# One phase for merging the heads and routing, a DRAM region per expert, results scattered to token order, and stages without loops

## What was changed

The batches of the attention and the rounds of the experts are written out instead of looped. `merge_heads` and `route` become `merge_and_route`, which goes batch by batch: the affinities of a batch are turned into a choice and into positions at once, and its eight tiles of rows are placed. The positions no longer depend on the counts of all experts, since each expert has a region of 4096 rows in `sorted_in`; they are summed up in PSUM by matmuls (region start, rank in the tile, counts of earlier tiles). The regions are filled with zeros by 24 DMAs during the attention. A row now has 129 elements, the last one the number of its token. Normalizing `y` and scaling the rows for the experts move from VectorE and GpSimd to ScalarE, adding to `X` from GpSimd to VectorE. The expert tile is loaded from an address in `tile_row`, and its result is scattered by an indirect DMA to the row of its token in `rows_out`, padding rows to places of their own. The combining reads `rows_out` by four plain DMAs. The softmax sums of half the batches are inverted as 128 x 256 instead of 64 x 512 elements, and the heads of a batch are waited for one batch at a time.

```diff
 def inverted_sums(io, p):
-    return io["inv_sums"][2 * H * p:2 * H * (p + 1), :].rearrange("h (c s) -> (h c) s", c=2)
+    return io["inv_sums"][2 * H * p:2 * H * (p + 1), :].rearrange("h (c s) -> (h c) s", c=SPLIT)
+SPLIT = 4
...
+TOKENS = T * P
+SPARE = E0 * P
+FILLS = 24
+FILL = (E0 * TOKENS + SPARE) * (D + 1) // (P * FILLS)
+assert FILL * P * FILLS == (E0 * TOKENS + SPARE) * (D + 1)
...
+        def batches(body):
+            for b in range(B):
+                body(b, b == B - 1)
...
+            def fill_regions(n):
+                sp.dma_start(io["sorted_in"].rearrange("r d -> (r d)").rearrange("(n p f) -> n p f", p=P, f=FILL)[n], zeros[:, :]
+                             ).then_inc(s_fill, 16)
...
                         max_rows(b * G + g + 1, (g + 1) % G)
+                    if 2 * (b * G + g) < FILLS:
+                        fill_regions(2 * (b * G + g))
+                        fill_regions(2 * (b * G + g) + 1)
...
+def merge_and_route(nc, io, keep):
...
             sp.dma_start(sums[:, :], softmax_sums(io, 1)).then_inc(s_sums, 16)
+            load_heads(0)
+            load_inverted(0)
             sp.dma_start(Wo[:, :], io["l0_w"][:, 5, :]).then_inc(s_w, 16)
+            load_heads(1)
+            load_inverted(1)
             sp.dma_start(C[:, :], io["centroids"]).then_inc(s_w, 16)
...
+            for b in range(B):
+                pool.wait_ge(s_pos, b + 1)
+                pool.wait_ge(s_xh, TB * (b + 1))
+                for t in range(TB * b, TB * (b + 1)):
+                    pool.indirect_dma_start(io["sorted_in"], bass.IndirectOffsetOnAxis(ap=pos[:, t:t + 1], axis=0),
+                                            XH[:, t, :], None).then_inc(s_sc, 16)
             pool.wait_ge(s_sc, 16 * T)
...
         def _(pe):
...
+            def affinity(b):
+                pe.wait_ge(s_xnT, b + 1)
+                if b >= 1:
+                    pe.wait_ge(s_ch, b)
+                for t in range(TB):
+                    mm = pe.matmul(a_ps[:, t, :], xnT[:, b % 2, t * P:(t + 1) * P], C[:, :], start=True, stop=True)
+                mm.then_inc(s_a, 1)
...
+            def places(b):
+                pe.wait_ge(s_ch, b + 1)
+                if b >= 1:
+                    pe.wait_ge(s_plc, b)
+                mine = chosen[:, b * TB:(b + 1) * TB, :]
+                pe.matmul(place_ps[:, 0:TB, :], ident_bf[:, :], regions[:, :].unsqueeze(1).broadcast_to([P, TB, E0]),
+                          start=True, stop=False)
+                pe.matmul(place_ps[:, 0:TB, :], behind[:, :], mine, start=False, stop=False)
+                for t in range(TB * b):
+                    pe.matmul(place_ps[:, 0:TB, :], ones[:, :], chosen[:, t, :].unsqueeze(1).broadcast_to([P, TB, E0]),
+                              start=False, stop=False)
+                for t in range(TB - 1):
+                    mm = pe.matmul(place_ps[:, t + 1:TB, :], ones[:, :],
+                                   chosen[:, b * TB + t, :].unsqueeze(1).broadcast_to([P, TB - 1 - t, E0]),
+                                   start=False, stop=(t == TB - 2))
+                if b == B - 1:
+                    for t in range(T):
+                        mm = pe.matmul(place_ps[:, TB, :], ones[:, :], chosen[:, t, :], start=(t == 0), stop=(t == T - 1))
+                mm.then_inc(s_plc, 1)
...
+            def expert_rows(b):
+                act.wait_ge(s_root["x"], 2 * b + 2)
+                act.wait_ge(s_xn, TB * (b + 1))
+                act.sem_inc(apart["act"], 1)
+                for t in range(TB):
+                    g = b * TB + t
+                    act.activation(XH[:, g, 0:D], XN[:, g, :], ACT.Copy, scale=rstd2[:, g:g + 1]).then_inc(s_xh, 1)
...
+            def choice(b):
+                r = slice(b * TB, (b + 1) * TB)
+                dve.wait_ge(s_a, b + 1)
+                dve.tensor_reduce(top[:, r], a_ps[:, :, :], AX.X, ALU.max).then_inc(s_top, 1)
+                dve.wait_ge(s_top, b + 1)
+                routed_step(dve.tensor_tensor(tied[:, :, :], a_ps[:, :, :], over_e(top[:, r]), ALU.is_equal))
+                if b == 0:
+                    dve.wait_ge(s_c, 10)
+                routed_step(dve.tensor_tensor(score[:, :, :], tied[:, :, :], early[:, :].unsqueeze(1).broadcast_to([P, TB, E0]), ALU.mult))
+                routed_step(dve.tensor_reduce(best[:, :], score[:, :, :], AX.X, ALU.max))
+                dve.tensor_tensor(chosen[:, r, :], score[:, :, :], over_e(best[:, :]), ALU.is_equal).then_inc(s_ch, 1)
+                dve.wait_ge(s_ch, b + 1)
+            def positions(b):
+                r = slice(b * TB, (b + 1) * TB)
+                dve.wait_ge(s_plc, b + 1)
+                routed_step(dve.tensor_tensor(place[:, :, :], place_ps[:, 0:TB, :], chosen[:, r, :], ALU.mult))
+                routed_step(dve.tensor_reduce(at[:, r], place[:, :, :], AX.X, ALU.add))
+                dve.tensor_copy(pos[:, r], at[:, r]).then_inc(s_pos, 1)
...
+            y_moments(0)
+            y_shift(0)
+            y_moments(1)
+            y_shift(1)
+            x_updated(0)
+            x_moments(0)
+            x_normed(0)
+            x_updated(1)
+            x_moments(1)
+            attention_rows(2)
+            x_normed(1)
+            choice(0)
+            attention_rows(3)
+            y_moments(2)
+            positions(0)
+            choice(1)
+            y_shift(2)
+            y_moments(3)
+            x_updated(2)
+            x_moments(2)
+            positions(1)
+            y_shift(3)
+            x_normed(2)
+            x_updated(3)
+            x_moments(3)
+            choice(2)
+            x_normed(3)
+            positions(2)
+            choice(3)
+            positions(3)
+            tile_list()
...
         def _(sp):
-            for r in range(RING):
-                sp.sem_inc(s_out[r], 16)
-                sp.dma_start(xs[:, r, :], io["sorted_in"][r * P:(r + 1) * P, :]).then_inc(s_ld[r], 16)
+            def load(i, r):
+                at = sp.value_load(tile_row[0:1, bass.ds(i, 1)], min_val=0, max_val=E0 * TOKENS + SPARE - P)
+                sp.dma_start(xs[:, r, :], io["sorted_in"][bass.ds(at, P), :]).then_inc(s_ld[r], 16)
+            for r in range(ROWS_RING):
+                load(r, r)
...
+                        sp.wait_ge(s_tr, k * ROWS_RING + r + 1)
+                        sp.wait_ge(s_to, k * ROWS_RING + r + 1)
+                        load(k * ROWS_RING + r + ROWS_RING, r)
...
+        @block.gpsimd
+        def _(pool):
+            def body(k, last):
+                for r in range(ROWS_RING):
+                    pool.wait_ge(s_to, k * ROWS_RING + r + 1)
+                    pool.wait_ge(s_yo, k * ROWS_RING + r + 3)
+                    pool.indirect_dma_start(io["rows_out"], bass.IndirectOffsetOnAxis(ap=to[:, r:r + 1], axis=0),
+                                            y[:, r % RING, :], None).then_inc(s_out[r], 16)
...
         def _(dve):
             def scale(k, r):
...
                 dve.wait_ge(s_tr, i + 1)
+                dve.tensor_tensor(to[:, r % ROWS_RING:r % ROWS_RING + 1], xs[:, r % ROWS_RING, D:D + 1], nobody[:, i:i + 1], ALU.max
+                                  ).then_inc(s_to, 1)
...
-                    dve.wait_ge(s_out[r], 16 * k + 16)
-                    dve.tensor_tensor(y[:, r, :], y_ps[r % 2][:, :], b2[:, bass.ds(e, 1), :].rearrange("p a d -> p (a d)"),
+                    if i >= RING:
+                        dve.wait_ge(s_out[(i - RING) % ROWS_RING], 16 * ((i - RING) // ROWS_RING + 1))
+                    dve.tensor_tensor(y[:, r % RING, :], y_ps[r % 2][:, :], b2[:, bass.ds(e, 1), :].rearrange("p a d -> p (a d)"),
...
+            rows = io["rows_out"][MAXTILES * P:, :].rearrange("(b t p) d -> b p t d", b=B, p=P)
+            for b in range(B):
+                sp.dma_start(back[:, b * TB:(b + 1) * TB, :], rows[b]).then_inc(s_g[b], 16)
             sp.dma_start(W[:, :, :], io["l1_w"]).then_inc(s_w, 16)
...
-    io["sorted_out"] = nc.dram_tensor("sorted_out", (MAXTILES * P, D), F32, kind="Internal").ap()
+    io["sorted_in"] = nc.dram_tensor("sorted_in", (E0 * TOKENS + SPARE, D + 1), F32, kind="Internal").ap()
+    io["rows_out"] = nc.dram_tensor("rows_out", (MAXTILES * P + TOKENS, D), F32, kind="Internal").ap()
...
```

More of the change, by code:

```diff
@@ L406, in causal_attention @@
         o_sb = m.sb("o_sb", [P, 2, 512])
-        sums, inv_sums = (m.sb(n, [2 * H * 2, S // 2]) for n in ("sums", "inv_sums"))
+        sums, inv_sums = (m.sb(n, [2 * H * SPLIT, S // SPLIT]) for n in ("sums", "inv_sums"))
+        zeros = m.sb("zeros", [P, FILL])
         st = [m.ps(f"st{i}", [P, 512]) for i in range(ST_RING)]
@@ L425, in causal_attention @@
         s_sums, s_is, s_iout = m.sem("sums_loaded"), m.sem("sums_inverted"), m.sem("inverted_sums_stored")
+        s_zero, s_fill = m.sem("zeros_made"), m.sem("regions_filled")
         apart = keep["apart"]
         block = ctx.enter_context(nc.Block())
[L429 to L433, removed]
+        def batches(body):
```

(219 more changed lines are left out.)

294 lines of the change are left out of this document (107 added, 187 removed).

## The computation

```python
def reference(...):
    x = x + LN(causal_attention_16_heads(LN(x)))       # x is 4 x 1024 x 128, rotary, softmax
    x = x + LN(L0_ffn(LN(x)))                          # below
    x = x + LN(banded_attention(LN(x)))                # softmax of modulated scores, projection
    x = x + LN(static_experts(LN(x)))                  # norm, linear, expert by position, gelu, linear

def _L0_ffn_ref(input_features, centroids, ln_g, ln_b, w1, b1, w2, b2):   # 4096 rows, 8 experts
    aff = x @ centroids.T
    assign = jnp.argmax(aff, axis=1)
    order = jnp.argsort(assign)
    xs = x[order]
    es = assign[order]
    alpha = jax.nn.sigmoid(jnp.take_along_axis(aff[order], es[:, None], axis=1))
    for e in range(nE):
        h = _layernorm(xs, ln_g[e], ln_b[e])
        h = jax.nn.relu(h @ w1[e].T + b1[e])
        ye = xs + h @ w2[e].T + b2[e]
        y = y + jnp.where((es == e)[:, None], ye, 0.0)
    out_sorted = alpha * y + (1.0 - alpha) * xs
    return out_sorted[inv].reshape(Bf, Sf, Df)
```

## Baseline

| what | value |
|---|---|
| time, median of 3 runs | 1252.93 us (1251.18 to 1258.09) |
| the profiled execution | 1252.17 us, its span 1250.5 us |
| granted TensorE clock, mean | 0.861 |
| busy PE / DVE / ACT / POOL | 923.1 / 822.0 / 687.3 / 275.3 us |
| first attention (60 to 599 us) | 539 us, PE busy 488.0 us |
| merge (599 to 679 us) | 80 us, DVE busy 55.2 us, PE 27.8 us |
| routing and placing (679 to 743 us) | 64 us, DVE busy 15.4 us, POOL 37.2 us |
| experts (743 to 838 us) | 95 us, PE busy 89.7 us |
| start of the combining (838 to 883 us) | 45 us, POOL busy 32.4 us, DVE 25.3 us |
| rest (883 us on) | 367 us, PE busy 284.7 us |

### One profiled run, no edit

How to read it: one execution, slowest core, us unless ns; L and a number is a source line. 1 busy time by engine, 2 the same in 40 slices (tenths; PEclk the granted TensorE clock), 3 DMA queues, 4 the chain that set the end, 5 groups by cost and what they waited for, 6 DMA issues and landing times. The chain is left out here.

```text
span 1250.5 us, 22538 instructions
## 1 busy us (share of the span) xinstructions
PE 923.1 (74%) x5995; PEld 532.6 (43%) x6043; DVE 822.0 (66%) x2095; ACT 687.3 (55%) x1410; POOL 275.3 (22%) x355
## 2 busy tenths in 40 slices
PE   5548999899989999998133019970665999967875
PEld 3223344334434444432133018960332767656754
DVE  6649688768877888770486204435736899977734
ACT  2330777767767777777011005540336899955764
POOL 3450222212222222222044440007100000002221
PEclk9777899989999999999665559995777999987987
DMA  9433022202221111000720311221004000000001
GB/s 216 151 113 103 9 62 73 72 30 73 75 64 50 63 57 57 23 19 27 208 102 16 99 47 55 59 57 50 14 0 160 13 13 15 8 3 1 2 17 51
DMA packets 50807, 72.77 MB, mean 58 GB/s; under 512 B 7836, under 2 KB 36124, under 8 KB 47772
## 3 DMA queue, kind: packets, MB, share of 16 engines
q1 hardware_dynamic: 48668, 67.44, 17.7%
q0 software_dynamic: 2048, 4.20, 1.2%
HBM read 41.08 MB, written 24.38 MB: 52 GB/s over the span
## 5 line engine op out<-in xcount | busy, mean ns | idle before, releaser
L586 DVE TENSOR_REDUCE p_block_max<-p_sq 128x4 f32<-128x512 f32 x576 | 362.3, 685 | 95.9 <-PE p_sq L511 95.8
L620 ACT ACTIVATE p_probs<-p_st 128x512 f32<-128x512 f32 (+3 forms) x768 | 333.5, 499 | 117.0 <-PE p_st L491 105.6
L491 PE MATMUL p_st<-q_operands,k_operands 128*128 128x512 bf16 (+3 forms) x721 | 232.4, 329 | 16.3 <-issue 7.8
L511 PE MATMUL p_sq<-k_operands,q_operands 96*128 96x128 bf16 (+3 forms) x1152 | 220.7, 285 | 7.7 <-DVE p_block_max L586 5.5
L538 PE MATMUL p_o_ps<-p_probs,v_with_ones 128*32 128x512 f32 (+3 forms) x1536 | 165.6, 504 | 0.6 <-ACT p_probs L620 0.6
L491 PEld LDWEIGHTS p_st<-q_operands,k_operands 128*128 128x128 bf16 x768 | 73.6, 97 | 174.7 <-ACT p_probs L620 140.7
L511 PEld LDWEIGHTS p_sq<-k_operands,q_operands 96*128 96x128 bf16 x1152 | 102.7, 101 | 72.6 <-DVE p_block_max L586 16.5
L681 POOL TENSOR_SCALAR_AFFINE_SELECT p_probs<-p_probs 128x512 f32<-128x512 f32 x128 | 81.4, 636 | 172.7 <-ACT p_probs L620 169.1
L1147 ACT ACTIVATE p_hT<-p_h_ps,ln_b 128x128 f32<-128x128 f32 x160 | 45.7, 369 | 109.4 <-PE p_h_ps L1107 108.9
L1440 PEld LDWEIGHTS p_y_ps<-VP,p_pT 128*128 128x128 f32 x512 | 61.6, 197 | 33.7 <-ACT p_pT L1484 28.0
L1440 PE MATMUL p_y_ps<-VP,p_pT 128*128 (+1 forms) x512 | 67.6, 287 | 10.4 <-ACT p_pT L1484 5.1
(11 more groups left out here) (220 smaller groups left out, 1512.6 us busy)
## 6 DMA issues: line engine op xcount, KB each, us to landing
q_operands<-q_parts SPq DMA_DIRECT2D x48, 192.0 KB
k_operands<-k_parts SPq DMA_DIRECT2D x48, 192.0 KB
heads_out<-p_o_sb SPq DMA_DIRECT2D x32, 256.0 KB, 2.3
w_all<-in_w SPq DMA_DIRECT2D x2, 2048.0 KB, 15.8
f_w<-in_f_w SPq DMA_DIRECT2D x2, 2048.0 KB, 10.0
q_parts<-p_split SPq DMA_DIRECT2D x4, 768.0 KB, 3.5
k_parts<-p_split SPq DMA_DIRECT2D x4, 768.0 KB, 3.5
sorted_in<-p_zeros SPq DMA_DIRECT2D x1, 2560.0 KB, 10.5
```

The lines of the kernel that those rows point to most:

```text
L491: pe.matmul(st[(GH * s + h) % ST_RING][:, 0:w], K4[:, g, h, kb * P:(kb + 1) * P], Q4[:, g, h, q0:q0 + w], start=True, stop=True).then_inc( ...
L511: mm = pe.matmul(bank[:, at * P:(at + w) * P], Q4[0:96, g, h, qb * P:(qb + 1) * P], K4[0:96, g, h, kb * P:(kb + w) * P], start=(r == 0 and ...
L586: dve.tensor_reduce(slots[:, g % 2, u // len(MAX_BANKS), :, :, :].rearrange("p i k s -> p (i k s)")[:, slot:slot + 3 * step + 1:step], sq[ ...
L620: act.activation(PT[:, s % 3, h, 0:w], st[(GH * s + h) % ST_RING][:, 0:w], ACT.Exp, scale=SCALE).then_inc(s_exp, 1)
```

## A guess before measuring

Ahead of the experts no engine but a chain binds: positions wait for all batches, then 32 indirect DMAs issue serially. Gains of 42 + 9 + 5 + 6 = 62 us give 1190 us, between 1172 and 1209 in 8 cases of 10.

## Measured

The edit saved 6.3% of the run time.

The changed kernel takes 1175.15 us (median of 4 runs, 1173.01 to 1177.94) against 1253.85 us, a ratio of 0.937 (95% interval 0.934 to 0.941): 78.7 us less. (Seven other runs of the kernel before, taken beside the experiments, have a median of 1251.43 us; against them it is 76.3 us less.) Its profiled execution took 1173.01 us, with a span of 1171.3 us.

| from mark to mark | before, us | after, us | gained |
|---|---|---|---|
| start to the last copy of attention output on ScalarE | 593.9 | 580.5 | 13.4 |
| to the first matmul of the experts | 151.9 | 110.4 | 41.5 |
| to the experts' last output on VectorE | 91.5 | 81.7 | 9.7 |
| to the third batch of the combining | 46.0 | 36.2 | 9.9 |
| to the first scores of the banded attention | 63.9 | 63.4 | 0.5 |

The account below looks back on a forecast made before the run.

Parts of the forecast that it names:

- what lies between attention and experts: Merge, routing and placing up to the experts' first matmul, forecast at 704 us: 42 us gained.
- The merge: Ahead of routing: stays bound by VectorE, 32.0 us busy of 44 per pair of batches, last batch ending about 672 us.
- The chain from there to the placing: Behind the merge: transposes and copy 2 us, affinities 3.5, choice and positions 2, 65 small matmuls 7.
- the 65 small matmuls of the positions: Last step of the routing before placing starts, forecast at 7 us.
- The affinities: Routing step behind transposes and copy, forecast at 3.5 us because 32 small matmuls took 3.64 us.
- The placing starts: Placing of the last batch's rows behind the last positions: eight DMAs, from 687 to 697 us.
- The 8 us from the placing to the experts' first matmul: Between placing and experts: the 8 us of the kernel before, kept, giving 704 us.
- The attention's loop: Attention without its loop: the 7.8 us in which TensorE waits for issue three times saved; 6 us net of zeros.
- The zeros: During the attention: 17.4 MB of zeros may take back 2 us of the gain there.
- The experts: Expert stage without its loop: tiles lose the fetch at each turn, about 5 us gained.
- The combining: Combining stage: four plain loads replace gathers, leaving about 10 us of 14.2 and 4.8 us waiting, 9 us gained.
- The feared way to the other side: Attention: zeros and longer code delay fetches and loads, some 4 us in each of 16 groups, 1258 us; slower 0.03.

## Looking back

### Why the prediction was right

Forecast were 1190 us, within 1172 to 1209; measured 1175.15 us. The side was right and the size short: 62 us of gain where 78.7 were measured, and 76.3 against seven other runs of the kernel before. By the first two profiles the shortfall lies in the attention (7.4 us), in the experts (4.7 us) and in a last part that the change does not touch (4.2 us); the forecast for what lies between attention and experts came within 0.5 us, in part by luck.

**The main cause is placing beside the merge.** Before, GpSimd issued 32 placing DMAs one after another, 1.27 us apart, behind the last positions. With a region for each expert a row's place depends only on the batches up to its own, so 24 of the 32 go out while later batches are merged and routed. Holding all of them back behind the last positions, in the otherwise unchanged new kernel, cost 33 us: 31.1 us up to the experts, and 2 us in them, where TensorE's granted clock was lower at the start (0.50 against 0.63 in the first 5 us). The prediction set 42 us for all that lies between attention and experts; the traces show 41.5. The 10.4 us that placing does not explain go with earlier positions: they come 92.7 us after the last attention output in place of 103.5. The merge is not shorter: with the choices and positions of the earlier batches in it, it ends at 81.4 in place of 76.0 us. Behind it, though, the chain to the positions takes 11.3 in place of 27.5 us, since the routing of four batches together, with its scan over tiles, is gone from there. This part is read from the two traces; no run put the old routing back.

**The steps behind the attention were not all sized well, and the errors cancel.** The merge was forecast to normalize its last batch 78 us after the attention and took 81.4. VectorE waited 8.1 and 4.0 us for the projections of batches 2 and 3, which TensorE takes up only behind the choice of batches 0 and 1. The chain from there to the placing was forecast at 15 us and took 11.8, because the 65 small matmuls of the positions took 2.6 us, not 7: they were priced like the affinity matmuls, at 0.11 us each, and cost 0.04. The affinities, forecast at 3.5 us, took 3.6 us by luck. That price came from 32 matmuls in 3.64 us at a granted clock of 1.00, and they were the affinities of two batches; the last batch alone has 16, and they ran at a clock of 0.50, at 0.22 us each. The same 32 had taken 6.84 us at a clock of 0.50 for the last two batches of the kernel before. The placing starts 93.1 us after the attention, as forecast, because the late merge (3.4 us more) and the short chain (3.2 us less) cancel. The 8 us from the placing to the experts' first matmul were read from the start of the last DMA; from its end they were 6.9 us before and are 7.5 us after.

**The attention's loop was mis-sized**: 7.8 us of waiting for issue less 2 us for the zeros, against 13.4 measured. The forecast took the issue waits for all that the loop costs. Of its three waits only two are turns of the loop, and each costs its stall (4.1 and 3.5 us) and then 3.4 and 2.6 us more, in which the matmuls behind it run at a granted clock of 0.50 (1.2 GHz). With this loop written out in the kernel before (and that of the banded attention, which by the trace gave 3 us at most), the two groups of 35.9 and 34.5 us took 28.4 us each, and the last output came 11.9 us earlier. Over all profiles, three with the loop and four without, it is 14.8 us by the means. The Trainium skill, page "Runtime: NRT & Kernel Launch", section "Instruction fetch mechanics", says that a taken branch whose target lies outside the instruction memory's window stalls for a fetch by DMA, and names this as a reason to write loops out; the trace agrees with its 4.1 us of issue at the turn and none without the loop. The page "TensorE: Matmul & The Clock Gate" of the Trainium skill, section "HAM oscillation — how this bites in real kernels", has an idle wait send TensorE back to the half clock so that the next work starts cold; by the trace's windows that is 1.00 before the stall and 0.50 behind it. The zeros, forecast at 2 us, cost 0.3 us at most by the groups: with 24 DMAs of 709.5 KB beside it, the attention keeps its 28.4 us a group (one had 28.7).

**The experts gained 9.7 us where 5 were forecast.** With the rounds alone written out the stage took 84.1 us in place of 91.5: the loop is worth 7.4 us. Its eight turns were in the forecast: one tile in four took 2.6 us where its neighbours took 2.0 to 2.2, some 4 us in all. Left out was what the loop costs those neighbours: with the rounds written out most tiles take 1.9 us, and the mean goes from 2.2 to 2.0. The last 2.4 us of this stage were not taken apart.

**The combining** was forecast to gain 9 us from plain loads in place of gathers and gained 9.9: its first batch waits 4.8 us less, and its second, which waited 4.8 us for GpSimd's gathers, not at all. No run took this part by itself.

**The feared way to the other side**, zeros and longer code that starve the attention, did not occur: in the new kernel's attention no single wait of TensorE's matmuls for issue is over 0.2 us, and it ended at 580.5 us, where with the loop written out and no zeros it ended at 581.9 us. (Its 4 us in each of 16 groups, on 1190 us, would have given 1254 us, not 1258.)

About 4 us of the difference between the two first profiles are no effect of the change. The kernel before needed 303.3 us for its last part in one profile and 298.2 in another, four profiles of other kernels with the same last part 299.1 to 300.2. The run with the two attention loops written out saved 18.2 us by the medians, where its first attention ended 11.9 or 14.6 us earlier, by which profile of the kernel before is taken; that such differences make up the rest was not shown, as the timed runs have no stages.

### What to carry to other kernels

Before an engine's long chain of issues is made faster, look at what its first member waits for. A position that depends on a global count holds back all rows; a region for each bin, paid for in memory that was idle, lets each batch go at once. Price the turn of a hardware loop from the period of the work around it, not from the issue wait, as the clock behind the stall can cost nearly as much again. When a price for small matmuls is taken from a row, look at the granted clock in that row, at how many tiles it covers, and at the number type. Cut the traces at common marks before crediting a difference to a change, and profile the same kernel twice before explaining 4 us.

### What the runs showed of the hardware

- A placing DMA took GpSimd 0.96 us; the one that ran beside VectorE's addition of two SBUF tiles took 1.83 us, in both profiles of the changed kernel, and 0.96 us in the kernel whose placing ran after the merge. Another beside such an addition took 1.15 us. VectorE's addition took 1.17 us with the DMA beside it and without, and the merge was 0.1 us longer without placing beside it, so this cost nothing here.
- 24 transfers of 709.5 KB landed in 4.7 us each (median) beside the attention, raising the traffic from 30 to 75 GB/s to about 110, and one group of 16 became longer, by 0.3 us. The stores of the attention's output landed in 5.7 instead of 2.3 us (2.4 us with the loops written out and no zeros).
- The exit of the attention's loop into its written-out last round cost nothing (28.45 us for that group), and nor did that of the experts' loop (2.05 us for that tile); only the turns back did.
- 65 bf16 matmuls of 8 to 64 columns took 2.6 us in a row, 0.04 us each, at a granted clock of 0.50. An affinity matmul of 8 columns in f32 took 0.21 to 0.22 us at that clock, and 0.11 us at 1.00.
